# The order of TensorE's products within a tile of the retention layer

**Trace summary.** The page is one execution under the profiler, slowest core; times in us unless marked ns, Lnnn a source line. Parts: engine busy times, 40 slices in busy tenths (PEclk is TensorE's granted clock), DMA queues, the critical chain, the costliest instruction groups (busy, mean ns, idle before and its releaser), DMA issues.

```text
span 995.0 us, 22895 instructions
## 1 busy us (share of the span) xinstructions
PE 878.4 (88%) x9093; PEld 446.3 (45%) x9098; DVE 763.1 (77%) x1156; ACT 654.6 (66%) x1285; POOL 390.0 (39%) x607
## 2 busy tenths in 40 slices
PE   8999999998877889888988778889989999999983
PEld 5777777777632443333663222336322222222232
DVE  4677675856587788887567498886889999999845
ACT  3555565655525778785556548765778888998981
POOL 3764767778332652135354111442441111111330
PEclk9999999999899999998998899999999999999995
DMA  8000000200501044111420611033106000100000
GB/s 302 1 2 1 1 2 1 75 1 1 153 1 42 22 132 141 39 41 57 140 63 22 185 23 40 8 111 94 50 13 193 21 20 21 39 2 3 5 22 22
DMA packets 49406, 52.53 MB, mean 53 GB/s; under 512 B 8874, under 2 KB 40618, under 8 KB 49140
## 3 DMA queue, kind: packets, MB, share of 16 engines
q1 hardware_dynamic: 45012, 48.12, 15.9%
q0 software_dynamic: 4288, 2.94, 1.1%
HBM read 32.37 MB, written 19.68 MB: 52 GB/s over the span
## 4 chain that ended last, share of the span: by engine, by line
PE 52%; DVE 29%; ACT 7%; issue 6%; DMA 3%; POOL 2%; SPq 1%; DVEq 0%; ACTq 0%; POOLq 0%
DVE arena L1972 20%; PE banks L1634 11%; PE banks L1599 7%; PE banks L1519 5%; ACT arena L1792 3%; PE banks L759 3%; PE banks L485 3%; PE banks L495 2%; PE banks L1709 2%; PE banks L1717 2%; PE banks L654 1%; PE banks L754 1%; PE banks L716 1%; PE banks L705 1%; ACT arena L521 1%
## 5 line engine op out<-in xcount | busy, mean ns | idle before, releaser
L1792 ACT ACTIVATE arena<-banks 128x512 f32<-128x512 f32 (+1 forms) x768 | 409.3, 587 | 109.2 <-PE banks L1599 78.0
L1972 DVE TENSOR_REDUCE arena<-banks 128x2 f32<-128x1024 f32 (+1 forms) x384 | 439.8, 1197 | 51.9 <-PE banks L1519 27.6
L1634 PE MATMUL banks<-arena 128*9 128x256 f32 (+1 forms) x3328 | 252.1, 378 | 6.7 <-ACT arena L1805 4.6
L1519 PE MATMUL banks<-arena 56*128 56x512 bf16 (+3 forms) x896 | 162.3, 364 | 34.2 <-DVE arena L1972 27.2
L1599 PE MATMUL banks<-arena 61*128 61x512 bf16 (+4 forms) x896 | 164.8, 367 | 26.7 <-ACT arena L1792 21.5
L1599 PEld LDWEIGHTS banks<-arena 61*128 61x128 bf16 (+1 forms) x896 | 44.5, 93 | 183.2 <-ACT arena L1792 155.1
L1376 POOL CAST arena<-arena 16x128 bf16<-16x128 f32 x32 | 8.9, 280 | 293.0 <-ACT arena L1860 289.0
L1634 PEld LDWEIGHTS banks<-arena 128*9 128x9 f32 x3328 | 51.4, 88 | 128.7 <-issue 80.5
L1519 PEld LDWEIGHTS banks<-arena 56*128 56x128 bf16 x896 | 45.0, 95 | 60.7 <-DVE arena L1972 47.8
L383 POOL TENSOR_TENSOR arena<-arena 128x8 f32<-128x8 f32 (+1 forms) x35 | 51.3, 1466 | 30.3 <-DVE arena L2136 27.9
L1386 POOL DMA_DIRECT2D arena<-arena x96 | 55.1, 577 | 10.7 <-POOL arena L1379 9.2
(11 more groups left out here) (243 smaller groups left out, 1442.7 us busy)
## 6 DMA issues: line engine op xcount, KB each, us to landing
arena<-k_products SPq DMA_DIRECT2D x32, 224.0 KB
arena<-q_products SPq DMA_DIRECT2D x64, 112.0 KB
q_products<-arena SPq DMA_DIRECT2D x16, 384.0 KB, 3.4
k_products<-arena SPq DMA_DIRECT2D x16, 384.0 KB, 3.8
arena<-e_w SPq DMA_DIRECT2D x22, 256.0 KB, 3.4
arena<-arena POOLq DMA_DIRECT2D x96, 4.0 KB, 1.8
sorted_rows<-c_pads SPq DMA_DIRECT2D x2, 709.5 KB, 9.3
arena<-sorted_rows SPq DMA_DIRECT2D x4, 258.0 KB, 3.2
```

The costliest lines, as they stand in the source:

```text
L1519: ins = nc.tensor.matmul(bank(first + par)[:, at:at + hi - lo], Qs[k_][rows, qc, y, qo:qo + P], Ks[k_][rows, y, lo:hi], start=True, stop=n ...
L1634: ins = nc.tensor.matmul(PS[h * VROWS:h * VROWS + VW, AV_BANK, o:end], V[:, b, kt, HG * g + h, :], Pr[u % PROBS][:, h, o:end], start=(kt = ...
L1792: s_.activation(Pr[s % PROBS][:, 2 * x + par, o:C], scores[:, o:C], ACT.Exp) \
L1972: v_.tensor_reduce(of[:, :, x], two_banks[:, :, 0:width], AX.X, ALU.max).then_inc(ring_dve, 1)
```

**Old kernel.**

| what | before |
|---|---|
| time, median of 3 | 996.72 us |
| the profiled execution: its time, its span | 996.77 us, 995.0 us |
| TensorE busy | 878.4 us (88%) |
| VectorE busy | 763.1 us (77%) |
| ScalarE busy | 654.6 us (66%) |
| GpSimd busy | 390.0 us (39%) |
| chain that ended last, TensorE's share | 52% |

**Computes.**

```python
q = rotary(x @ Wq.T); k = rotary(x @ Wk.T)      # 8 heads of 64
v = x @ Wv.T;         g = x @ Wg.T              # 8 heads of 128
scores = (q @ k.T) * D ** -0.5 * decay          # causal decay per head, no softmax
o = scores @ v
o = group_norm(o) * gn_weight + gn_bias
x = layernorm(x + (o * silu(g)) @ Wo.T)
# then: latent attention with experts, attention, a ternary product
```

**Change tried.** Within a tile, the carried state's products stand directly behind the scores, then the increment, then the gate product and the side product, then the output. The wait for the values' copy (`v_copied`) moves up with the carried products. The gate product of the last tile gets one more wait (`y_added`).

```diff
                     ins.then_inc(sc_done, 1)
-                i = n - 1
-                if 0 <= i < NTILE:
-                    if n == 1:
-                        pe.wait_ge(load["gv"], 32)
-                    if n + 1 < NTILE:
-                        pe.wait_ge(rot_muls, n + 2)
-                    else:
-                        pe.wait_ge(g_silu, i)
-                    gate_product(pe, i)
-                use_bank7(n, 1)
+                    pe.wait_ge(v_copied, n + 1)
+                    ready(pe, state_ready, n)
+                    if not first:
+                        for p4 in range(4):
+                            for par in range(2):
+                                rows = slice(par * RD, (par + 1) * RD)
+                                nc.tensor.matmul(bank(2 + par)[:, p4 * P:(p4 + 1) * P], qkT[rows, p4, :],
+                                                 state[(n - 1) % 2][rows, p4 * P:(p4 + 1) * P],
+                                                 start=(p4 == 0), stop=False, skip_group_check=True)
                 if this:
-                    pe.wait_ge(v_copied, n + 1)
                     if last:
...
                         ins.then_inc(delta_done, 1)
+                i = n - 1
+                if 0 <= i < NTILE:
+                    if n == 1:
+                        pe.wait_ge(load["gv"], 32)
+                    if n + 1 < NTILE:
+                        pe.wait_ge(rot_muls, n + 2)
+                    else:
+                        pe.wait_ge(g_silu, i)
+                        pe.wait_ge(y_added, n - 2)
+                    gate_product(pe, i)
+                use_bank7(n, 1)
                 if this:
-                    ready(pe, state_ready, n)
-                    if not first:
-                        for p4 in range(4):
-                            for par in range(2):
-                                rows = slice(par * RD, (par + 1) * RD)
-                                nc.tensor.matmul(bank(2 + par)[:, p4 * P:(p4 + 1) * P], qkT[rows, p4, :],
-                                                 state[(n - 1) % 2][rows, p4 * P:(p4 + 1) * P],
-                                                 start=(p4 == 0), stop=False, skip_group_check=True)
                     pe.wait_ge(sc_masked, n + 1)
```

**Forecast.** TensorE was taken to bound the kernel where the change acts. Shape changes, 4.75 us less 0.5 us, plus 1.5 us of the gate's wait gave 5.75 us saved and 991.0 us, range 988.5 to 994.5.

**After the run.** Run time went down by 0.6%.

| | before | after |
|---|---|---|
| median of 20 runs each | 998.25 us | 991.76 us |
| ratio, 95% interval | | 0.994 (0.9926 to 0.9955) |
| the profiled execution: its time, its span | 996.77 us, 995.0 us | 989.01 us, 987.2 us |
| TensorE busy | 878.4 us (88%) | 875.0 us (89%) |
| VectorE busy | 763.1 us (77%) | 763.2 us (77%) |

The change makes the kernel 0.6% faster, about 6.0 us (0.006 of 998.25 us; the interval is 4.5 to 7.4 us); the two medians themselves lie 6.5 us apart. Single runs of either kernel spread over some 7 us.

A forecast was written before the change was run, and what follows sets the result against it.

The forecast's parts named there:

- fewer changes of the array's shape: Retention on TensorE: 25 fewer changes between full and halved array use, 0.19 us each, 4.75 us, less 0.5 us.
- The gate's wait: Gate product waiting for VectorE's rotation in three tiles: other products fill it, saving 1.5 us of 2.9 us.
- The values' copy: ScalarE's copy, needed earlier by the carried products: ends at 100.43 us, scores at 100.83 us, so should cost nothing.
- The danger named: Late copy each tile, or later gate delaying Silu; free shape changes: 0.5 us in 16 tiles, 1002 us; slower 0.05.

**Why the prediction was right.**

The change was forecast to save 5.75 us and to bring the kernel to 991.0 us. It saved about 6.0 us, with an interval of 4.5 to 7.4 us, and the median is 991.76 us. That the median lies so near is partly luck: the forecast started from 996.72 us, the median of 3 runs, where 20 runs gave 998.25 us. The saving itself is the better test, and the tiles of the retention test its terms one by one.

**The main cause: fewer changes of the array's shape.** The forecast put 0.19 us on each change between full and halved use of TensorE's array and counted 25 fewer. In ordinary tiles (2 to 5, with no side product), in which the gate had never waited, each tile became 0.40 us shorter, for two changes: tiles 3 to 5 went from 14.79 us to 14.39 us. The carried products behind the scores fell from 1.09 us to 0.89 us, the output behind the gate from 1.98 us to 1.79 us. That it is the shapes was shown with the same groups in other orders. With the carried products alone moved up, or with the increment put ahead of them, there are four changes and an ordinary tile took 14.58 us or 14.59 us. With the gate between the increment and the carried products there are five, as before, and it took 14.78 us. Just exchanging increment and carried products in the changed kernel gave 0.20 us of every ordinary tile back, though their waits stayed the same (in tiles 3 to 5 0.55 us or 0.56 us before the scores). The Trainium skill, in "TensorEngine Tiling (Array Packing)", Tiling Modes, Key Properties, says that changing the tiling mode, not merely the tile, drains TensorE. The traces fit that and give a price, 0.19 to 0.20 us a change; what TensorE does in this time no run here shows.

**What counts as a change.** The forecast spoke of full against halved use, but its count took every change, 64 rows to 64 columns too. The count was the right one: carried products behind the increment took 1.09 us, behind the scores 0.89 us. The changed kernel itself shows it: changes between full and halved use alone would be two fewer in tile 8, which has no carried products, and none fewer in tiles 9 and 13, where a 64-row side product stands behind the gate. All three gained one change's worth, 0.19, 0.21 and 0.20 us.

**The gate's wait.** It was forecast that filling the gate's wait for VectorE, 2.9 us in all, would bring 1.5 us, and that GpSimd, which makes the next tile's rotated queries, would take back the rest and 0.5 us of the shapes' gain. The waits lay in four tiles (1, 6, 10 and 14), not three, with 0.47, 0.80, 0.82 and 0.83 us. In tiles 6 and 10 nothing came of it: they gained -0.02 us and 0.04 us, shape changes included, because TensorE then stood 1.79 us and 0.88 us before the next queries. When GpSimd's roots for the next layer's norm were left out, both waits vanished and the two tiles took 1.95 us and 1.04 us less. In tiles 1 and 14 the gain stayed, 0.62 us and 1.10 us with their shape changes. So the waits that were really saved are those of tiles 1 and 14, 1.30 us, against the 1.5 us of the forecast.

**The values' copy.** The carried products need ScalarE's copy of the values. It was forecast not to hold them up, and in ordinary tiles it doesn't: in the changed kernel it ends at 98.61 us in one tile, and the products start at 98.81 us right behind the scores. In tile 1 it does come last, at 28.28 us, and the carried products start at 28.34 us:

```profile
27.16 1.16 PE L716 MATMUL banks<-arena 64*128 64x128 f32 x16
27.26 1.02 ACT L953 ACTIVATE arena<-banks 128x1024 f32<-128x1024 f32 x1 [1.29 <-PE banks L705]
...
28.34 1.16 PE L725 MATMUL banks<-arena 64*128 64x128 f32 x16
```

These rows are of the kernel after; L953 is the copy. The products (L725) start 1.18 us after the scores (L716), where 0.97 us is usual (97.84 us to 98.81 us): 0.2 us is lost in this tile alone.

**The danger named.** The forecast's way to a loss was a late copy in every tile, or a later gate that holds up ScalarE's Silu and with it bank 7. It didn't come: TensorE's wait before the projection, which uses bank 7, is 0.7 us before and after, and the scores' wait for ScalarE's affine 5.3 us before and after. Its price of 1002 us, from 0.5 us in 16 tiles, adds up from 996.72 us only if the 2.9 us at the gate are saved all the same, which the forecast did not say.

**The sum.** Up to the projection in the last tile the traces show 5.42 us for the order itself (5.04 us to the last tile's turning, 0.38 us in it). That is 1.30 us of the gate's waits and 4.1 us of shape changes, where the forecast had 1.5 us and 4.25 us; it is 0.3 us under the forecast. The timed 6.0 us, with its interval, agrees, but is too coarse to test the terms. What stays open: in the profiled run before the change the last gate ran at half the clock for 1.62 us more, and after it didn't. Such a drop behind the same wait of 2.3 us stands in the four traces with other orders and in neither of the two with the changed order (the changed kernel, and the one without GpSimd's roots). So it may fall on some runs or hang on the order; how much of the timed gain it holds wasn't settled.

**What to carry to other kernels.**

When TensorE runs without gaps, look at how long equal groups take behind different neighbours: a group that is 0.2 us longer behind another shape, as the output and the carried products were here, marks a price that reordering alone can save, so put products with the same array shape next to each other, as far as their operands are ready. Filling a wait pays only in those tiles where no other engine's chain takes the time back: follow the chain to the next wait before counting it. With single runs that spread by 7 us, the distance between the same instruction in successive tiles settles tenths of a microsecond that whole times can't.

**What the hardware showed that was not expected.**

After a wait of TensorE of about 2.3 us in the last tile the granted clock fell to half in four of six traces (0.53 in the kernel before, between 244 and 246 us) and stayed at 1.00 in the other two, with the same wait ahead of it. In the run with the increment ahead of the carried products, the last gate took 2.85 us from its start to the next group's, against 1.79 us in the changed kernel, and the scores and the carried products ahead of it took twice their time. So two profiled executions can differ by 1.6 us or more through the clock alone; whether these orders bring the drop about was not settled, and the granted clock has to be looked at before two traces are compared.
